# A gated recurrence with routed experts: the 32x32 products of the chunk inverse taken in pairs of batches

## The edit

The four `Q.X` and four `Q.T` steps take batches 0 and 1 as one product and batches 2 and 3 as another. The stationary operand is 64x64 with the two 32x32 matrices on its diagonal and zeros beside them; the moving operand is 64 rows by 32 columns. VectorE writes these block-diagonal operands: `n_b` (now with its strict part only, twice) and `y_t` get 64 columns for each unit, with masks (`strict`, `low`) that hold the zeros. The other half of what `n_b` was goes into a tile of its own, `n_r`. The mask step is reordered: `t_0` is now taken from PSUM, and `m_k` comes last, behind the transpose, with a semaphore that `P.v` waits for. Some semaphores of the routing and the gate are merged, which changes no operation. The edits of `Q.X0` and `Q.T0` below are made for the other three levels in the same way.

```diff
-CONSTS = [("ident", 128), ("ones_bd", 128), ("tri", B * SL), ("within", 2 * L), ("pairs", L), ("eye", L), ("low", 4 * L), ("iota", E),
+CONSTS = [("ident", 128), ("ones_bd", 128), ("tri", B * SL), ("within", 2 * L), ("pairs", L), ("eye", L), ("low", 8 * L), ("strict", 2 * L), ("iota", E),
...
         n_b, m_k = ([carve(UN, 2 * L) for _ in range(2)] for _ in range(2))
+        n_r = [carve(UN, L) for _ in range(2)]
         k_tok, b_tok = ([carve(UN, HS) for _ in range(2)] for _ in range(2))
         tu = [carve(2, UN, L) for _ in range(2)]
-        y_t = carve(UN, L)
+        y_t = carve(UN, 2 * L)
         w_s, sa = carve(C), carve(C)
         ysq, yn, z = carve(CH, C), carve(CH, C), carve(CH, C)
...
+            def paired(x):
+                return x.rearrange("p u (j t) -> p u j t", j=2)
+
+            def twice(x, at):
+                return x.rearrange("p (u t) -> p u t", u=UN)[:, :, at:at + L].unsqueeze(2).broadcast_to([128, UN, 2, L])
+
+            def by_pair(mask):
+                return mask.rearrange("p (j t) -> p j t", j=2).unsqueeze(1).broadcast_to([128, UN, 2, L])
+
+            def low_of(level):
+                return by_pair(cst["low"][:, level * 2 * L:(level + 1) * 2 * L])
 
...
                     dve.wait_ge(s["m_ps"], n)
                     within = cst["within"].unsqueeze(1).broadcast_to([128, UN, 2 * L])
                     t_0, u_0 = tu[par][:, 0], tu[par][:, 1]
-                    V.tensor_tensor(n_b[par], ps[:, 2, :].rearrange("p (u x) -> p u x", u=UN), within, ALU.mult).then_inc(s["nb_ok"], 1)
-                    dve.wait_ge(s["nb_ok"], n)
-                    V.tensor_tensor(t_0, n_b[par][:, :, 0:L], cst["pairs"].unsqueeze(1).broadcast_to([128, UN, L]), ALU.mult).then_inc(s["t0_ok"], 1)
-                    V.tensor_tensor(m_k[par], ps[:, 3, :].rearrange("p (u x) -> p u x", u=UN), within, ALU.mult)
+                    scores = ps[:, 2, :].rearrange("p (u x) -> p u x", u=UN)
+                    V.tensor_tensor(t_0, scores[:, :, 0:L], cst["pairs"].unsqueeze(1).broadcast_to([128, UN, L]), ALU.mult).then_inc(s["t0_ok"], 1)
+                    V.tensor_tensor(n_r[par], scores[:, :, L:2 * L], cst["within"][:, L:2 * L].unsqueeze(1).broadcast_to([128, UN, L]), ALU.mult)
                     dve.wait_ge(s["t0_ok"], 2 * i + 1)
                     V.tensor_tensor(t_0, t_0, cst["eye"].unsqueeze(1).broadcast_to([128, UN, L]), ALU.add).then_inc(s["t0_ok"], 1)
+                    V.tensor_tensor(paired(n_b[par]), twice(ps[:, 2, :], 0), by_pair(cst["strict"]), ALU.mult).then_inc(s["nb_ok"], 1)
                     dve.wait_ge(s["t0_ok"], 2 * i + 2)
                     V.transpose(flat(u_0), flat(t_0)).then_inc(s["u_ok"], 1)
+                    V.tensor_tensor(m_k[par], ps[:, 3, :].rearrange("p (u x) -> p u x", u=UN), within, ALU.mult).then_inc(s["mk_ok"], 1)
                 elif step == "Q.X0":
                     dve.wait_ge(s["x_ps"], 4 * i + 1)
-                    V.tensor_tensor(y_t, ps[:, 4, 0:UN * L].rearrange("p (u t) -> p u t", u=UN),
-                                    cst["low"][:, 0 * L:1 * L].unsqueeze(1).broadcast_to([128, UN, L]), ALU.mult).then_inc(s["x_ok"], 1)
+                    V.tensor_tensor(paired(y_t), twice(ps[:, 4, 0:UN * L], 0), low_of(0), ALU.mult).then_inc(s["x_ok"], 1)
                 elif step == "Q.T0":
                     dve.wait_ge(s["t_ps"], 4 * i + 1)
...
                     pe.wait_ge(s["mix_ok"], 6 * i + 3)
+                    after(pe, "mk_ok", i)
                     by_token(w_sb["v"], mix[2], 3).then_inc(s["v_ps"], 1)
...
                 elif step == "Q.X0":
                     pe.wait_ge(s["u_ok"], 4 * i + 1)
                     for u in range(UN):
-                        for b in range(B):
-                            q = quarter(b)
-                            last = mul(ps[q, 4, u * L:(u + 1) * L], n_b[par][q, u, 0:L], u_m[q, u, :], start=True, stop=True)
+                        for e in range(2):
+                            q = half(e)
+                            last = mul(ps[q, 4, u * L:(u + 1) * L], n_b[par][q, u, :], u_m[q, u, :], start=True, stop=True)
                     last.then_inc(s["x_ps"], 1)
                 elif step == "Q.T0":
                     pe.wait_ge(s["x_ok"], 4 * i + 1)
                     for u in range(UN):
-                        for b in range(B):
-                            q = quarter(b)
+                        for e in range(2):
+                            q = half(e)
                             last = mul(ps[q, 6, u * L:(u + 1) * L], y_t[q, u, :], t_m[q, u, :], start=True, stop=True)
                     last.then_inc(s["t_ps"], 1)
...
-                            last = mul(ps[q, 5, 0 * C + h * HS:0 * C + (h + 1) * HS], n_b[par][q, 0 * H + h, L:2 * L], sa[q, half(h)],
+                            last = mul(ps[q, 5, 0 * C + h * HS:0 * C + (h + 1) * HS], n_r[par][q, 0 * H + h, :], sa[q, half(h)],
                                        start=False, stop=True)
...
-        "low": np.concatenate(low, axis=1),
+        "low": np.concatenate([m * (row[:, None] // L % 2 == j) for m in low for j in range(2)], axis=1).astype(f),
+        "strict": np.concatenate([strict * (row[:, None] // L % 2 == j) for j in range(2)], axis=1).astype(f),
```

More of the change, by code:

```diff
@@ L173, in build @@
         ps = ctx.enter_context(nc.psum_tensor("ps", [128, 8, 512], F32))
-        names = """route consts_in bias_in wk_in wr_in weights_in ids_in rows_in0 rows_in1 rows_in zeroed m_half w_half s_half biased res_ok stats1_ok
+        names = """wg_sum wg_inv fold_ps fold_ok route_ps top_ok route consts_in bias_in wk_in wr_in weights_in ids_in rows_in0 rows_in1 rows_in zeroed m_half w_half s_half biased res_ok stats1_ok
         mom1_ok sd1_ok rstd1_ok lessm_ok xn_ok xT_ps xT_carry xT_ok xx_ok mix_ok k_ps kk_ok sq_ok r_ps v_ps v_ok lv_ps lv_ok
@@ L178, in build @@
         lnk_ok key_ok rk_ok ar_ok rt_ps rt_ok kP_ok bP_ok tokk_ps tokk_ok tokb_ps tokb_ok vsum_ok vmean_ok vc_ok rtv_ok
-        rtvb_ok m_ps nb_ok t0_ok u_ok x_ps x_ok t_ps t_ok w_ps w_ok sa_ps sa_ok s_ps y_ps s_ok0 s_sum s_ok1 ysq_ok yvar_ok
+        rtvb_ok m_ps nb_ok mk_ok t0_ok u_ok x_ps x_ok t_ps t_ok w_ps w_ok sa_ps sa_ok s_ps y_ps s_ok0 s_sum s_ok1 ysq_ok yvar_ok
         lny_ok yrs_ok yn_ok yg_ok z_ok zT_ps zT_ok o_ps slab_ok zero_ok ffn_in b2_in w2_in stats2_ok mom2_ok sd2_ok rstd2_ok
-        lessm2_ok xn2_ok wgsq_ok wgsum_ok wgmax_ok wgln_ok wginv_ok wgn_ok wgT_ps wgT_ok wl_ps wl_ok xT2_ps xT2_ok lg2_ps
-        logits_ok topv_ok topi_ok topf_ok onehot_ok dif_ok exp_ok ffn_set trash_in res_kept xn2_kept tot_ps wanted_ok slot_ok lists_ps
+        lessm2_ok xn2_ok wgn_ok xT2_ps xT2_ok lg2_ps
+        logits_ok onehot_ok dif_ok exp_ok ffn_set trash_in res_kept xn2_kept wanted_ok slot_ok
         lists_ok owner_u w1_in0 w1_in1 w1_in2 xs_in0 xs_in1 xs_in2 xs_in3 xsT_ps xsT_ok h_ps pre_ok act_ok o2_ps ob_ok o2_ok
@@ L458, in emit @@
                 elif step == "E.norm" and i == EARLY:
[L459 to L462, removed]
+                    act.wait_ge(s["wg_sum"], 3)
+                    A.activation(wgs[0:E, 1:2], wgs[0:E, 1:2], ACT.Ln).then_inc(s["wg_inv"], 1)
+                    act.wait_ge(s["wg_inv"], 1)
+                    A.activation(wgs[0:E, 2:3], wgs[0:E, 1:2], ACT.Exp, scale=-0.5).then_inc(s["wg_inv"], 1)
                 elif step == "E.turn" and i == EARLY:
-                    act.wait_ge(s["wgT_ps"], 1)
-                    A.copy(wgT[0:G, :], ps[0:G, 0, 0:E]).then_inc(s["wgT_ok"], 1)
+                    act.wait_ge(s["fold_ps"], 1)
+                    A.copy(wgT[0:G, :], ps[0:G, 0, 0:E]).then_inc(s["fold_ok"], 1)
                 elif step == "E.fold" and i == EARLY:
-                    act.wait_ge(s["wl_ps"], 1)
-                    A.copy(flat(wl), ps[:, 0, 0:2 * E]).then_inc(s["wl_ok"], 1)
+                    act.wait_ge(s["fold_ps"], 2)
+                    A.copy(flat(wl), ps[:, 0, 0:2 * E]).then_inc(s["fold_ok"], 1)
                 elif step == "O.zT":
@@ L620, in emit @@
                     dve.wait_ge(s["x_ps"], 4 * i + 2)
-                    V.tensor_tensor(y_t, ps[:, 4, 0:UN * L].rearrange("p (u t) -> p u t", u=UN),
-                                    cst["low"][:, 1 * L:2 * L].unsqueeze(1).broadcast_to([128, UN, L]), ALU.mult).then_inc(s["x_ok"], 1)
+                    V.tensor_tensor(paired(y_t), twice(ps[:, 4, 0:UN * L], 0), low_of(1), ALU.mult).then_inc(s["x_ok"], 1)
                 elif step == "Q.T1":
@@ L629, in emit @@
                     dve.wait_ge(s["x_ps"], 4 * i + 3)
-                    V.tensor_tensor(y_t, ps[:, 4, 0:UN * L].rearrange("p (u t) -> p u t", u=UN),
-                                    cst["low"][:, 2 * L:3 * L].unsqueeze(1).broadcast_to([128, UN, L]), ALU.mult).then_inc(s["x_ok"], 1)
+                    V.tensor_tensor(paired(y_t), twice(ps[:, 4, 0:UN * L], 0), low_of(2), ALU.mult).then_inc(s["x_ok"], 1)
                 elif step == "Q.T2":
@@ L638, in emit @@
```

(36 more changed lines are left out.)

## The computation

```python
def step(S, xs):
    r_, w_, k_, v_, a_, b_ = xs
    sa = jnp.einsum('bhij,bhj->bhi', S, a_)
    S = S * w_[:, :, None, :] + sa[..., None] * b_[:, :, None, :] + v_[..., None] * k_[:, :, None, :]
    y = jnp.einsum('bhij,bhj->bhi', S, r_)
    return (S, y)
...
h = _L0_tok_ref(x, L0_tok_weight, L0_tok_bias)
h = h + _L0_attn_ref(_layernorm(h, axis=-1), ...)   # projections, gates, the recurrence, output projection
h = h + _L0_ffn_ref(_layernorm(h, axis=-1), ...)    # top-1 of 8 experts, 256 -> 512 -> 256, gelu
```

## Where the time went without the edit

| | before |
|---|---|
| time, median of 3 | 523.48 us (520.6 to 528.0) |
| profiled execution: its own time | 517.96 us |
| its span | 516.1 us |
| TensorE matmul busy | 435.0 us, 84% |
| TensorE weight load busy (beside the matmuls) | 353.0 us, 68% |
| VectorE busy | 286.7 us, 56% |
| ScalarE busy | 207.6 us, 40% |
| chain that ended last, by engine | TensorE 68%, VectorE 14%, ScalarE 5% |
| one slab in the steady part, L809 at 212.95 to L809 at 250.13 us | 37.2 us |
| of it the inverse's steps on TensorE | L931, L938, L945, L952, L981 |

### Its profile

How to read it: one execution, slowest core, us unless ns; L and a number is a source line. 1 busy time by engine, 2 the same in 40 slices (tenths; PEclk the granted TensorE clock), 3 DMA queues, 4 the chain that set the end, 5 groups by cost and what they waited for, 6 DMA issues and landing times.

```text
span 516.1 us, 23422 instructions
## 1 busy us (share of the span) xinstructions
PE 435.0 (84%) x10735; PEld 353.0 (68%) x10735; DVE 286.7 (56%) x665; ACT 207.6 (40%) x429; POOL 169.8 (33%) x155
## 2 busy tenths in 40 slices
PE   0568999999998899999999999899442599999992
PEld 0437777787776677778778777778332599898881
DVE  3529685694784387687596486433326134344331
ACT  0355663663761475474573552211221022222220
POOL 4723434234232153153152252110100224444431
PEclk9986999999998999999999999857765589999998
DMA  7300000000029000000001001000010547778740
GB/s 250 102 21 1 4 4 5 4 4 27 4 61 383 13 4 25 25 5 24 24 4 44 5 4 46 4 4 23 22 59 10 176 141 250 219 231 229 223 143 30
DMA packets 14703, 36.89 MB, mean 71 GB/s; under 512 B 2154, under 2 KB 7150, under 8 KB 14478
## 3 DMA queue, kind: packets, MB, share of 16 engines
q1 hardware_dynamic: 10862, 24.24, 14.5%
q0 software_dynamic: 3744, 11.15, 7.0%
HBM read 28.18 MB, written 7.21 MB: 69 GB/s over the span
## 4 chain that ended last, share of the span: by engine, by line
PE 68%; DVE 14%; issue 6%; ACT 5%; DMA 4%; POOL 1%; another core or an unknown queue 1%; SPq 0%; DVEq 0%; ACTq 0%
PE ps L1207 8%; PE ps L1196 7%; PE ps L816 6%; PE ps L809 5%; PE ps L921 3%; DVE arena L530 3%; PE ps L821 2%; DMA arena<-kept,arena 2%; PE ps L1148 2%; PE ps L828 2%; PE ps L1059 2%; PE ps L1175 1%; PE ps L862 1%; PE ps L897 1%; PE ps L868 1%
## 5 line engine op out<-in xcount | busy, mean ns | idle before, releaser
L530 DVE SCALAR_TENSOR_TENSOR arena<-arena 128x256 f32<-128x256 f32 x96 | 48.4, 555 | 8.3 <-PE ps L862 3.9
L309 POOL DMA_INDIRECT arena<-kept,arena x23 | 22.2, 966 | 78.2 <-DVE arena L785 41.6
L1207 PE MATMUL ps<-arena 128*128 x184 | 44.9, 386 | 2.7 <-issue 2.6
L1196 PEld LDWEIGHTS ps<-arena 128*128 128x128 f32 x368 | 46.0, 197 | 1.2
L1196 PE MATMUL ps<-arena 128*128 128x128 f32 x368 | 46.1, 280 | 0.0
L485 ACT COPY arena<-ps 128x256 f32<-128x256 f32 x23 | 8.6, 372 | 79.7 <-PE ps L1185 79.7
L1207 PEld LDWEIGHTS ps<-arena 128*128 128x128 f32 x184 | 33.0, 189 | 9.3 <-issue 5.2
L809 PE MATMUL ps<-arena 128*128 128x256 f32 x128 | 36.3, 433 | 2.6 <-DVE arena L530 2.6
L816 PE MATMUL ps<-arena 128*128 128x256 f32 x128 | 34.5, 416 | 0.0
L809 PEld LDWEIGHTS ps<-arena 128*128 128x128 f32 x128 | 26.7, 218 | 8.0 <-issue 3.1
L279 POOL TENSOR_TENSOR arena<-arena 128x512 f32<-128x512 f32 x8 | 8.4, 1044 | 68.3 <-ACT arena L368 68.3
(11 more groups left out here) (263 smaller groups left out, 1057.3 us busy)
## 6 DMA issues: line engine op xcount, KB each, us to landing
arena<-W SPq DMA_DIRECT2D x23, 514.0 KB
kept<-arena SPq DMA_DIRECT2D x16, 256.0 KB, 3.5
arena<-W SPq DMA_DIRECT2D x8, 512.0 KB, 6.7
arena<-W SPq DMA_DIRECT2D x4, 256.0 KB, 5.1
arena<-b SPq DMA_DIRECT2D x1, 1024.0 KB, 11.2
arena<-consts SPq DMA_DIRECT2D x1, 822.0 KB, 4.8
arena<-kept,arena POOLq DMA_INDIRECT x23, 3.4
out<-arena POOLq DMA_INDIRECT x23
```

Source lines behind the costliest of these rows:

```text
L309: pool.indirect_dma_start(out=x_s[q % XB].rearrange("p w x -> p (w x)"), out_offset=None, in_=kept[:, :], in_offset=bass.IndirectOffsetOnA ...
L530: last = V.scalar_tensor_tensor(out=mix[j % 3][:, p, :], in0=xx[:, p].rearrange("p b t -> p (b t)"), scalar=mixed_by[MIXES[j]][:, p:p + 1] ...
L1196: last = mm(ps[:, 2 + b, m * 128:(m + 1) * 128], W1_s[q % WB][:, p * HID + m * 128:p * HID + (m + 1) * 128], x_sT[b][:, p, :], start=p == ...
L1207: last = mm(ps[:, 6 + b, 0:C], hT[b][:, m, :], W2_sb[:, bass.ds(e * (HC * C) + m * C, C)], start=m == 0, stop=m == HC - 1)
```

## Forecast, written ahead of the run

The prediction took the recurrence as bound by TensorE: 523.5 + 14 (five chain steps) + 2 (VectorE's mask) + 2 (hidden steps), about 541 us, less a little for slack, so 540 us, range 527 to 549.

## Measured

Run time went up by 3.9%.

The changed kernel takes 547.96 us (median of 10 runs) against 525.72 us for the kernel before in the same rounds. The ratio of the two is 1.039, with a 95% interval of 1.031 to 1.048, so the change costs about 20.6 us. The ratio is lower than that of the two medians (22.2 us apart) because it leaves out, for each kernel, runs that were over 1.5% above its fastest one.

What follows compares the result with a forecast made beforehand.

Steps and rivals of the forecast that it cites:

- The length of a step: Step of the inverse on TensorE: sixteen loads per tile plus the start, about 1.0 to 1.08 us against 0.68.
- the start of a step: Fixed part of each inverse step on TensorE, put at about 0.1 us beside 0.88 to 0.98 us of records.
- The strongest other side: Inverse records bound by dispatch, not load: 32 take 0.34 us, five steps give back 14 us, about 512 us; faster: 0.07.
- five of the eight steps: Inverse steps on the chain of waits on TensorE: each costs some 0.36 us more, 14 us in 8 slabs.
- the other three: Inverse steps beside a stretch that VectorE sets, where TensorE has little room: may add another 1 to 4 us.
- VectorE's part: Wider write of the masked factor, 682 ns against 410; the last on the chain costs 0.27 us, 2 us in 8 slabs.

## Review

### Why the prediction was right, and where it missed

**The cause.** The change made one product of 64x64 out of two of 32x32 in the eight steps of each inverse, and cost 20.6 us (medians of 525.7 us before and 548.0 us after, ratio 1.039). The loss comes from the 64 columns of stationary operand that each product now loads into its tile. They stretch a step of the inverse on TensorE from 0.68 to 1.05 us although it has half the products. With loads of 32 rows and 32 columns put back in all eight steps, and everything else as changed, the kernel took 525.5 us against 526.5 before (ratio 1.002) and a step 0.68 us. With loads of 64 rows and 32 columns it took 525.9 us and a step 0.69 us. So neither the rows, nor VectorE's wider writes, nor the reordered masks hold the loss.

**The length of a step was forecast right.** The forecast took it from loads that nothing hides (122 ns for 128 columns, so an estimated 55 to 61 ns for 64), sixteen of them in each of two tiles, and 0.1 us for the start of a step, which no row gave: 1.0 to 1.08 us. Measured was 1.05 us, 66 ns for each of the sixteen, so only the sum of the two terms is confirmed. The load of a 64x64 operand took 134 ns in the trace, against 105 for 32x32 and 106 for 64 rows by 32 columns. A run that streamed 64 columns in place of 32 against the same loads kept the step at 1.05 us, so it is not the stream that sets the pace.

The Trainium skill, "TensorE: Matmul & The Clock Gate", section "LDWEIGHTS (loading the stationary operand)", says that the time of a load goes with its columns, P / 1.2 ns, and not with its rows. The trace agrees on rows and on the slope: 105 and 106 ns for 32 columns at 32 and 64 rows, 133 and 134 ns for 64 columns, so 28 ns for 32 columns more, where an estimate by that formula has 27. It does not agree on the length as a whole: by the same formula 64 columns are an estimated 53 ns, and the trace has 134 ns for one load, and the step comes to 66 ns for each; the measured figures decide here.

**The strongest other side did not come.** It was that the records (a float32 product is two) are bound by dispatch, so that half as many take half the time, 0.34 us, and 512 us in all. In the trace 32 records of 64x64 took 1.05 us, and 64 records of 64 rows by 32 columns 0.69 us.

**What was mis-sized: how many steps count.** The forecast put five of the eight steps in full into the length of a slab, because the chain of waits of one slab named five, and gave the other three 1 to 4 us in all. All eight count. In that slab TensorE had been busy for 36.75 of 37.18 us, so it had 0.43 us to give, and three steps want 1.1. In the next slab of the same trace the chain stayed on TensorE and named all eight. With the change the two slabs grew from 37.18 and 38.01 us to 39.85 us each, by 2.67 and 1.84 us, where eight times 0.37 us are 2.96 and the idle time taken up (0.23 and 0.61 us) goes off. For eight slabs that makes an estimated 15 to 21 us, and 20.6 us were measured (ratio 1.039 on 525.7 us), against 16.5 forecast. The step that failed is the reading that work beside the chain has room: in a stretch that another engine sets, TensorE was itself full to within half a microsecond. That the time, 548.0 us, still lies within the stated 527 to 549 us owes something to the width of that range.

**VectorE's part was too small to see.** The forecast gave it 2 us, for the one wider mask on the chain, which did go from 0.34 to 0.61 us. With VectorE writing `y_t` narrow beside the wide products, two slabs took 39.57 and 39.93 us against 39.85 us twice. With the narrow products beside the wide writes, two slabs took 37.63 and 37.60 us against 37.18 and 38.01 us, and the ratio of the whole times was 1.002 (0.997 to 1.008). So the 2 us are neither confirmed nor refuted.

**What the forecast left out: the clock.** In stretches at half clock the wide step took 1.92 us against 1.08 us for the narrow one, so it loses 0.84 us there and not 0.37. And the changed kernel spent longer at that level. With 64 streamed columns in place of 32, and the same 1.05 us steps and the same slabs of 39.85 to 39.9 us, the kernel took 530.8 us with a mean granted clock of 0.905 to 0.931 over its runs (ratio 1.012 to the kernel before), against 548.0 us at 0.877 to 0.898 (ratio 1.039). So 17 of the 22 us between the medians of the kernels before and after are gone without any step being shorter. From span and mean clock of the profiled executions (0.50 and 1.00 being the two levels) an estimated 93 us of the kernel before, 122 us of the changed one and 86 us of this run passed at half clock. The changed kernel's profiled execution is 26.8 us longer than that of the kernel before. One slab, in which the clock fell, accounts for 6.7 us of that (39.9 us before, 46.6 after), and the part behind the last slab start, with two more inverses and most of the time at half clock, for 10 us. The kernel before ran at 0.876 to 0.908, little above the changed one. That slabs counted at full clock come near 20.6 us is in part luck: the stretches at half clock add to it, and not every slab gave its 2.67 us. How much of the loss the clock holds, apart from the length of the steps, was not separated.

### What to carry to other kernels

Two small products fused into one block-diagonal product are no saving where the loads of the stationary operand set the pace: count the columns loaded per tile and the tiles that work side by side, not the instructions. Here 64 records of 32 columns over four tiles took 0.68 us and 32 records of 64 columns over two took 1.05 us. And before work beside the chain of waits is called hidden, take the busy time of its engine in that window: with 0.43 us free in 37.18 us, nearly every added microsecond counts, whatever engine the chain names. Read the chain of more than one round, too: here that of one slab named five steps and that of the next all eight.

### What was not expected of the hardware

Streaming 64 columns in place of 32 made the changed kernel faster, although no step got shorter. Two kernels with 64 streamed columns in the inverse's products had a mean granted clock of 0.905 to 0.931 (64x64 loads) and 0.906 to 0.923 (32x32 loads), and times of 530.8 and 530.7 us, with slabs at full clock of 39.85 and 39.3 us. At a slab of 39.85 us with 32 streamed columns, the changed kernel had 0.877 to 0.898 and 548.0 us. At 185 to 190 us the granted clock was 0.50 in the changed kernel and 1.00 in the one with 64 streamed columns, right after the same wait of TensorE. The streamed width is all that these two differ in, so the higher clock came with it; why it did was not tested. With 32x32 loads the gap is less clear, as the kernel with 32 streamed columns had 0.881 to 0.914.

In the stretch that VectorE sets, two of its token-mixing operations took 1.67 us together after the change against 0.88 us before. Nothing in the diff touches them. In the changed kernel a GpSimd operation of 1.07 us began 0.3 us after them and ran beside them; in the kernel before and in the one with 32x32 products and wide writes, which took 0.88 us too, it began when they were all but done. That fits a cost of running side by side, but no run was made for it. TensorE stood idle for only 0.20 us of that stretch, so little of a slab would come back if VectorE were faster there.
